# Laplacian along rows behind attention: from matrix products over interleaved rows to additions within a partition that holds eight consecutive rows

## What was changed

A partition p now holds rows 8p to 8p+7 of a batch. Rows 1 to 6 of a partition get lap_y from their neighbours in the same partition, by two operations of VectorE in react; rows 0 and 7 get it from one side product "lap" for a batch (four matmuls, one PSUM bank). The factor -2 of lap_y goes into ScalarE's scale. The loads and stores of x1, the homes of the rows and the reading of z_t by "attend" follow the new order. The plan of the side products is new: "react" stands in steps of its own, the two first "turn_du" of batch 0 stand in group 5, "rank" of batch 0 stands one step earlier, and for batch 1 the sum of the last heads and its transpose stand ahead of all "attend".

```diff
-ROW_ORDER = (2, 3, 0, 1)
-LAP_ORDER = (3, 2, 1, 0)
+ROW_ORDER = (3, 0, 1, 2)
+REACT_AT = {(NG + 1, 6): 3, (NG + 1, 7): 0, (NG + 1, 9): 1, (NG + 1, 11): 2}
+REACT_BEHIND = {("x", 2): 1, ("second", 0): 2}
...
+    top, end = eye.copy(), eye.copy()
+    top[0, 0] = end[P - 1, P - 1] = 2
...
+        "edge_top": top, "edge_end": end, "from_above": np.eye(P, k=1), "from_below": np.eye(P, k=-1),
+        "line": SB * p[:, None] + np.arange(SB)[None, :],
...
-        ROUTE_PLAN = ([("lap", i) for i in LAP_ORDER] + [("turn_du", LAP_ORDER[0]), ("turn_du", LAP_ORDER[1])]
-                      + [(what, LAP_ORDER[k]) for k in range(2) for what in ("logits", "turn_du_next")]
-                      + [("logits", LAP_ORDER[2]), ("logits", LAP_ORDER[3]), ("rank", 0)])
+        ROUTE_PLAN = [("lap", 0), ("turn_du", ROW_ORDER[0]), ("turn_du", ROW_ORDER[1])]
+        for k_ in range(SB // 2):
+            ROUTE_PLAN += [("logits", ROW_ORDER[k_])] + [("turn_du", i_) for i_ in ROW_ORDER[k_ + 2:k_ + 3]]
+        ROUTE_PLAN.append(("rank", 0))
...
                 if n == NG + 1:
-                    for (what, i), s in zip(ROUTE_PLAN[0:4], (6, 8, 9, 11)):
+                    for (what, i), s in zip(ROUTE_PLAN[0:3], (8, 10, 11)):
                 if n == NG + 2:
-                    for (what, i), s in zip(ROUTE_PLAN[4:13], (1, 2, 3, 4, 5, 6, 7, 8, 10)):
+                    for (what, i), s in zip(ROUTE_PLAN[3:10], (1, 2, 3, 4, 5, 6, 9)):
...
-        LAST_PLAN = ([("attend", i, 1) for i in ROW_ORDER[0:2]] + [("sum", 0, 2 * NG - 1), ("turn_z", 0, 1)]
-                     + [("attend", i, 1) for i in ROW_ORDER[2:4]] + [(what, i, 1) for what, i in ROUTE_PLAN])
+        LAST_PLAN = ([("sum", 0, 2 * NG - 1), ("turn_z", 0, 1)] + [("attend", i, 1) for i in ROW_ORDER]
+                     + [(what, i, 1) for what, i in ROUTE_PLAN])
-        EARLY = [("x", 0, 3), ("first", 0, 1), ("x", 1, 0), ("h", 0, 2), ("first", 1, 2), ("x", 2, 0), ("second", 0, 2),
-                 ("h", 1, 2), ("first", 2, 2), ("x", 3, 0), ("second", 1, 2), ("h", 2, 1), ("first", 3, 1), ("x", 4, 0),
-                 ("second", 2, 0), ("h", 3, 1), ...
+        EARLY = [("x", 0, 3), ("first", 0, 1), ("x", 1, 0), ("h", 0, 2), ("first", 1, 1), ("x", 2, 0), ("second", 0, 2),
+                 ("h", 1, 2), ("first", 2, 2), ("x", 3, 0), ("second", 1, 2), ("h", 2, 0), ("first", 3, 1), ("x", 4, 0),
+                 ("second", 2, 0), ("h", 3, 0), ...
...
-                         x.rearrange("b (i p) d -> p b i d", p=P)).then_inc(x1_in, 16)
+                         x.rearrange("b (p i) d -> p b i d", p=P)).then_inc(x1_in, 16)
...
                 elif what == "attend":
-                    pe.wait_ge(z_turned, 2 * b + (1 if i >= 2 else 2))
+                    pe.wait_ge(z_turned, 2 * b + 2)
                     for k in range(2):
-                        at_ = (2 * i + k) * P
-                        ins = t_.matmul(bank[:, k * D:(k + 1) * D], z_t[0:DH + 1, at_:at_ + P], wo_rows[:],
+                        ins = t_.matmul(bank[:, k * D:(k + 1) * D],
+                                        z_t[0:DH + 1].rearrange("d (p i) -> d i p", i=SB)[:, 2 * i + k], wo_rows[:],
                                         start=True, stop=True)
                 elif what == "lap":
-                    read("attend", ROW_ORDER[1] if i == SB // 2 - 1 and ROW_ORDER[0] == i - 1 else ROW_ORDER[-1])
-                    for k in range(2):
-                        r = 2 * i + k
-                        terms = [("lap_first" if r == 0 else "lap_last" if r == SB - 1 else "lap_mid", r)]
-                        terms += [("lap_prev", r - 1)] if r else []
-                        terms += [("lap_next", r + 1)] if r < SB - 1 else []
+                    read("attend", ROW_ORDER[-1])
+                    for k, terms in enumerate(((("from_above", SB - 1), ("edge_top", 1)),
+                                               (("from_below", 0), ("edge_end", SB - 2)))):
...
                 elif what == "turn_du":
-                    read("lap", i)
+                    if i in (0, SB // 2 - 1):
+                        read("lap", 0)
+                    else:
+                        pe.wait_ge(reacted, b * SB // 2 + ROW_ORDER.index(i) + 1)
...
-                if what == "lap":
-                    react(b, i)
+                if what == "lap" and b:
+                    for pair in ROW_ORDER[0:2]:
+                        react(b, pair)
...
                 elif what == "lap":
-                    rows = du[:, b * SB + 2 * i:b * SB + 2 * i + 2]
+                    rows = du[:, b * SB:(b + 1) * SB:SB - 1]
...
             def react(b, i):
...
+                first, last = max(2 * i, 1), min(2 * i + 1, SB - 2)
+                own = slice(b * SB + first, b * SB + last + 1)
+                for side_ in (-1, 1):
+                    near = slice(own.start + side_, own.stop + side_)
+                    steps.do(v.scalar_tensor_tensor(out=du[:, own], in0=x1[:, near], scalar=z_cols[:, 1, b:b + 1],
+                                                    in1=du[:, own], op0=ALU.mult, op1=ALU.add))
                 dve.sem_inc(reacted, 1)
...
                 for s, uses in enumerate(at_):
+                    if (n, s) in REACT_AT:
+                        react(0, REACT_AT[n, s])
                     for use in uses:
                         side(*use)
...
+                if (what, t) in REACT_BEHIND:
+                    react(1, REACT_BEHIND[what, t])
```

More of the change, by code:

```diff
@@ L119 @@
 CONST_PARTS = [("sheared", JB), ("row", SB), ("identity", P), ("mask_qk", P), ("mask_kq", P), ("before", P),
-               ("lap_mid", P), ("lap_first", P), ("lap_last", P), ("lap_prev", P), ("lap_next", P),
+               ("edge_top", P), ("edge_end", P), ("from_above", P), ("from_below", P), ("line", SB),
                ("experts", E), ("tiles", SLOT_TILES), ("column", D), ("ones", P), ("partition", 1), ("rows", 1)]
@@ L143, in constants @@
         "before": p[:, None] < p[None, :],
-        "lap_mid": second, "lap_first": first, "lap_last": last, "lap_prev": prev, "lap_next": nxt,
+        "edge_top": top, "edge_end": end, "from_above": np.eye(P, k=1), "from_below": np.eye(P, k=-1),
+        "line": SB * p[:, None] + np.arange(SB)[None, :],
         "experts": np.broadcast_to(np.arange(E), (P, E)),
@@ L487, in warp_stages @@
             yield "project", 0
-        ROUTE_PLAN = ([("lap", i) for i in LAP_ORDER] + [("turn_du", LAP_ORDER[0]), ("turn_du", LAP_ORDER[1])]
-                      + [(what, LAP_ORDER[k]) for k in range(2) for what in ("logits", "turn_du_next")]
-                      + [("logits", LAP_ORDER[2]), ("logits", LAP_ORDER[3]), ("rank", 0)])
-        ROUTE_PLAN = [("turn_du", LAP_ORDER[LAP_ORDER.index(i) + 2]) if what == "turn_du_next" else (what, i)
-                      for what, i in ROUTE_PLAN]
+        ROUTE_PLAN = [("lap", 0), ("turn_du", ROW_ORDER[0]), ("turn_du", ROW_ORDER[1])]
+        for k_ in range(SB // 2):
+            ROUTE_PLAN += [("logits", ROW_ORDER[k_])] + [("turn_du", i_) for i_ in ROW_ORDER[k_ + 2:k_ + 3]]
+        ROUTE_PLAN.append(("rank", 0))
         def attention_plan():
@@ L703, in store_base @@
                 sp.wait_ge(x1_ready, SB * (b + 1))
-                sp.dma_start(results[P + b * S:P + (b + 1) * S].rearrange("(i p) d -> p i d", p=P),
+                sp.dma_start(results[P + b * S:P + (b + 1) * S].rearrange("(p i) d -> p i d", p=P),
                              x1[:, b * SB:(b + 1) * SB]).then_inc(base_stored, 16)
@@ L1367, in side @@
                 elif what == "attend":
-                    pe.wait_ge(z_turned, 2 * b + (1 if i >= 2 else 2))
+                    pe.wait_ge(z_turned, 2 * b + 2)
                     for k in range(2):
-                        at_ = (2 * i + k) * P
-                        ins = t_.matmul(bank[:, k * D:(k + 1) * D], z_t[0:DH + 1, at_:at_ + P], wo_rows[:],
+                        ins = t_.matmul(bank[:, k * D:(k + 1) * D],
+                                        z_t[0:DH + 1].rearrange("d (p i) -> d i p", i=SB)[:, 2 * i + k], wo_rows[:],
                                         start=True, stop=True)
                 elif what == "lap":
-                    read("attend", ROW_ORDER[1] if i == SB // 2 - 1 and ROW_ORDER[0] == i - 1 else ROW_ORDER[-1])
-                    for k in range(2):
-                        r = 2 * i + k
-                        terms = [("lap_first" if r == 0 else "lap_last" if r == SB - 1 else "lap_mid", r)]
-                        terms += [("lap_prev", r - 1)] if r else []
-                        terms += [("lap_next", r + 1)] if r < SB - 1 else []
+                    read("attend", ROW_ORDER[-1])
+                    for k, terms in enumerate(((("from_above", SB - 1), ("edge_top", 1)),
+                                               (("from_below", 0), ("edge_end", SB - 2)))):
                         for m, (name, row) in enumerate(terms):
```

(21 more changed lines are left out.)

## The computation

```python
# x: (2, 1024, 256); the attention is over the warped x, 16 heads, causal
x = x + attention(warp(x), ...)
def cond2(y, zX, zY, zR):                                   # dx = dy = 1
    yp_x = pad(y, ((0, 0), (0, 0), (1, 1)), mode='reflect')
    lap_x = yp_x[:, :, :-2] - 2.0 * y + yp_x[:, :, 2:]      # along a row
    yp_y = pad(y, ((0, 0), (1, 1), (0, 0)), mode='reflect')
    lap_y = yp_y[:, :-2, :] - 2.0 * y + yp_y[:, 2:, :]      # from row to row
    return zX * lap_x + zY * lap_y + zR * y * (1.0 - y)
def ffn(u):                                                 # 8 experts, 2 for each row
    logits = u @ W_router + b_router
    top_vals, top_idx = top_k(logits, 2)                    # softmax over the two
    for e in range(8):
        final += (relu(u @ W1[e] + b1[e]) @ W2[e] + b2[e]) * weight[e]
    return final
return x + ffn(cond2(x, ...))
```

## Baseline

| what | us |
|---|---|
| time, median of 3 | 967.61 (964.36 to 970.36) |
| the profiled execution: its own time | 970.7 |
| its span in the trace | 968.5 |
| PE busy | 730.9 (75% of the span) |
| DVE busy | 514.0 (53%) |
| ACT busy | 359.5 (37%) |
| POOL busy | 312.0 (32%) |
| chain that ended last: PE / DVE / DMA / issue | 56% / 16% / 13% / 6% |
| mean granted TensorE clock | 0.894 of full speed |

### Profiler output for the unedited kernel

One profiled execution on the slowest core, in us unless ns is written; L12 is line 12 of the kernel. 1 busy time (PEld: TensorE's weight loads), 2 busy tenths in 40 slices (PEclk: granted clock), 3 DMA queues, 4 the chain that ended last, 5 costly groups with the idle time before them and its releaser, 6 DMA issues.

```text
span 968.5 us, 13622 instructions
## 1 busy us (share of the span) xinstructions
PE 730.9 (75%) x4035; PEld 438.5 (45%) x4035; DVE 514.0 (53%) x1052; ACT 359.5 (37%) x912; POOL 312.0 (32%) x292
## 2 busy tenths in 40 slices
PE   0251222365579889889999998998889999999993
PEld 0241111132224333534445443775656666666663
DVE  6163555697666675577787772556323333333330
ACT  0122333353358645455464566122212222222220
POOL 0113455495698933100200025105311122111221
PEclk9965555596699999999999998999989999999997
DMA  8597888689763304989801005959869999899961
GB/s 275 172 320 264 275 291 301 224 296 331 195 225 111 110 22 134 310 262 347 294 1 45 1 26 173 337 172 288 291 188 299 297 295 296 285 378 312 294 175 15
DMA packets 136206, 216.13 MB, mean 223 GB/s; under 512 B 10357, under 2 KB 102058, under 8 KB 135978
## 3 DMA queue, kind: packets, MB, share of 16 engines
q1 hardware_dynamic: 114808, 150.78, 47.7%
q0 software_dynamic: 16784, 61.51, 20.2%
q10 hardware_dynamic: 4546, 3.08, 1.0%
HBM read 160.87 MB, written 56.37 MB: 224 GB/s over the span
## 4 chain that ended last, share of the span: by engine, by line
PE 56%; DVE 16%; DMA 13%; issue 6%; POOL 4%; ACT 3%; SPq 1%; POOLq 0%; ACTq 0%; DVEq 0%
PE psum L1478 14%; PE psum L1494 14%; DVE arena L1720 7%; PE psum L1419 5%; PE psum L1248 5%; PE psum L1433 4%; PE psum L1485 3%; DMA arena<-table,tap_col 3%; DMA arena<-qk_rows 2%; DMA table<-arena 2%; POOL arena L874 2%; PE psum L1382 2%; POOL pairs_x L1009 1%; PE psum L1261 1%; DMA padded<-zeros 1%
## 5 line engine op out<-in xcount | busy, mean ns | idle before, releaser
L1171 ACT ACTIVATE arena<-psum 128x512 f32<-128x512 f32 (+3 forms) x384 | 170.5, 492 | 129.5 <-PE psum L1438 90.4
L1720 DVE TENSOR_REDUCE arena<-psum 128x2 f32<-128x1024 f32 (+2 forms) x192 | 176.3, 955 | 63.3 <-PE psum L1254 47.4
L1220 ACT ACTIVATE arena<-psum,b_cols 128x128 f32<-128x128 f32 x312 | 84.7, 382 | 260.5 <-PE psum L1485 260.5
L1494 PE MATMUL psum<-arena 128*128 128x256 f32 x624 | 144.6, 386 | 6.0 <-ACT arena L1220 6.0
L1478 PE MATMUL psum<-arena 128*128 128x512 f32 x312 | 144.6, 607 | 2.1 <-issue 2.1
L1248 PE MATMUL psum<-arena 96*128 96x512 bf16 (+3 forms) x384 | 108.5, 348 | 31.8 <-DMA arena<-qk_rows 17.1
L1494 PEld LDWEIGHTS psum<-arena 128*128 128x128 f32 x624 | 118.0, 194 | 22.4 <-issue 7.2
L1433 PE MATMUL psum<-arena 99*128 99x512 bf16 (+3 forms) x384 | 113.6, 333 | 15.3 <-ACT arena L1171 9.5
L2034 DVE COPY arena<-psum 128x1024 f32<-128x1024 f32 x39 | 47.7, 1224 | 100.5 <-PE psum L1478 100.2
L1478 PEld LDWEIGHTS psum<-arena 128*128 128x128 f32 x312 | 57.9, 196 | 61.4 <-issue 61.4
L1419 PE MATMUL psum<-arena 128*32 128x512 f32 (+3 forms) x768 | 82.8, 503 | 0.5 <-ACT arena L1171 0.5
(11 more groups left out here) (215 smaller groups left out, 986.9 us busy)
## 6 DMA issues: line engine op xcount, KB each, us to landing
arena<-L_ffn_W SPq DMA_DIRECT2D x78, 1024.0 KB, 6.2
pairs_x<-zeros SPq DMA_DIRECT2D x4, 4160.0 KB, 25.7
arena<-qk_rows SPq DMA_DIRECT2D x16, 768.0 KB, 11.3
table<-arena SPq DMA_DIRECT2D x20, 384.0 KB, 9.9
qk_rows<-arena SPq DMA_DIRECT2D x16, 384.0 KB, 5.6
arena<-pairs_x SPq DMA_DIRECT2D x39, 130.0 KB, 5.2
qk_rows<-arena SPq DMA_DIRECT2D x16, 256.0 KB, 5.8
padded<-arena SPq DMA_DIRECT2D x2, 1328.0 KB
```

The costliest lines, as they stand in the source:

```text
L1171: nc.scalar.activation(probs[at % 2][h][:, q0:512], banks[turn % SCORE_BANKS][:, q0:512], ACT.Exp, scale=DH ** -0.5).then_inc(exp_done, 1)
L1220: ins = nc.scalar.activation(hidden_t[:, f], banks[3 + f // 4][:, (f % 4) * P:(f % 4 + 1) * P], ACT.Relu, bias=b1_cols[:, bass.ds(e, 1), f])
L1494: ins = t_.matmul(banks[5][:, 0:D], hidden_t[:, f], w2_slot[u][:, f], start=f == 0, stop=f == FC - 1)
L1720: return v.reduce_max(part[:, 2 * pair:2 * pair + 2, qb], psum[:, first:first + 2, 0:keys], AX_X)
```

## Measured

The edit cost 2.2% of the run time.

| | us |
|---|---|
| before, median | 969.49 |
| after, median | 991.58 |
| ratio | 1.0221 (1.0185 to 1.0256) |

The kernel became about 21 us slower.

What follows compares the result with a forecast made beforehand. The prediction took TensorE to bound both places where the change acts, late attention and the first expert tiles. Its terms, -4 - 4.8 + 3 + 1 - 1, came near -6 us, giving 961.5 us, range 953 to 969.

Steps and rivals of the forecast that it cites:

- TensorE's products lay on the path: Late attention groups and first expert tiles: lap_y products stand on the chain that ended last; TensorE loses some 18 us there.
- the 8.8 us counted there: First expert tiles: TensorE's work taken off the path for batch 1, of which about 4 us are given back.
- The size of what stays: Four lap_y matmuls for each batch remain on TensorE, put at about 1 us.
- VectorE would give back only about 5 of 9 us in group 5: Attention group 5: TensorE comes to wait for VectorE, so about 4 of 9 us are kept as gain.
- the +2.5 us of VectorE: VectorE's net added work for each batch: eight additions at 4.8 us less three dropped PSUM readings at 2.25 us.
- the half clock costs about 1 us in all: New gaps of TensorE are followed by transposes at half speed, costing about 1 us more.
- the first expert tiles would still gain about 1 us, -4.8 + 3 + 1: First expert tiles: 4.8 us gained from products, about 3 lost to the exposed sum and transpose, about 1 to new gaps.
- the -4.8: First expert tiles: gain kept from TensorE's removed products, 8.8 us less about 4 given back waiting for VectorE.
- an earlier rank saves 1 us: Plan of the side products: an earlier rank saves about 1 us.
- The strongest way to the other side: VectorE's backlog delays group 6's maxima; exposed sum and gaps half-clock the first tile; near 972 us, no separate chance given.

## Looking back

### Why the prediction was wrong

The prediction was 961.5 us, 953 to 969, with 0.07 for slower by over 1%; measured were 991.6 against 969.5 us.

**Main cause.** lap_y moved from TensorE onto VectorE, whose list is run in order and holds, in the same steps, the readings that let TensorE go on. Eight additions for each batch (four of 512 elements at 0.75 us and four of 256 at 0.49 us, 5.0 us) stand ahead of row maxima in group 5 and of the reading of lap among the first expert tiles. Without these additions the changed kernel took 530.9 us from group 4 of attention to the end, with them 545.7 us. Of these 14.8 us, 3.3 lie in the last expert tile and the end, where no addition stands; about 11 are theirs, 6.4 in group 5 and 4.9 ahead of the eleventh tile. The second part is the new plan, 6.0 us in groups 6 and 7. The whole loss from group 4 on is 545.7 - 529.3 = 16.4 us.

**That TensorE's products lay on the path: right in group 5 alone.** With TensorE's products for both batches cut to 16 of 44 in the kernel before and nothing put on VectorE, the time fell by 0.61% (0.41 to 0.81), 5.3 us for 12.4 us of TensorE's busy time. Group 5 gave back 4.4 us of 5.6. The first expert tiles gave back 1.0 us up to the start of the eleventh, with waits of 1.63 and 1.62 us for VectorE's readings of lap, so hardly any of the 8.8 us counted there lay on the path. The size of what stays was off too: the four products of a batch take 1.9 to 2.0 us, not 1 us, since each stands in the trace as two matmuls.

**That VectorE would give back only about 5 of 9 us in group 5: this step failed.** The prediction saw that VectorE becomes what TensorE waits for, and still booked a gain of 4 us there; measured is a loss of 3.2 us (44.0 to 47.2). Without the additions the group takes 40.8 us, a gain of 3.2 us, so the form of the sum was right for react as it had been. But the +2.5 us of VectorE was mis-sized for this group and taken as small beside TensorE's 9 us: VectorE's busy time there rose by 4.5 us (34.2 to 38.7), as copies of two turn_du came into the group as well (1.4 us). And the additions cost 6.4 us there, more than their own 5.0 us: TensorE's waits of over 0.9 us for row maxima there are 2.00, 1.06, 2.13 and 1.86 us with them, 0.95 and 1.62 us without.

**That the half clock costs about 1 us in all: mis-sized.** Waits of 2.00, 2.13 and 1.86 us in group 5 came with a granted clock of 0.91 for the group, some 8.5 us at 1.2 GHz, where the group had run at 2.4 GHz throughout before and does so again without the additions. At half speed 8.5 us do the work of 4.3, so it may have cost up to 4.3 us here, an estimate. It is a consequence of the waits for VectorE. With products that nobody reads put into the gaps, the clock of the group was 0.97 and the group took 49.2 us, so a better clock alone did not bring the time back; what those products cost is not separated from it.

**That the first expert tiles would still gain about 1 us, -4.8 + 3 + 1: failed.** The stretch behind attention lost 7.0 us, 5.4 of them by the start of the eleventh tile. The exposed sum of the last heads and the clock behind it were seen about rightly: waits of 1.82 and 0.92 us, the first tile's first product at half speed (6.4 us, before 5.2), and the second tile starts 3.5 us later than before. What failed is the -4.8: TensorE's missing products gave nothing back. In this stretch the additions cost 4.9 us up to the eleventh tile. TensorE waited 2.00 us for the reading of lap behind react, a wait that is gone without the additions, and 2.78 us for a copy of turn_du, of which 2.57 us stay without them. The layout alone, with that sum exposed and 16 products for a batch still on TensorE, lengthened the stretch by 1.5 us (371.3 to 372.8).

**That an earlier rank saves 1 us: failed.** The new plan cost 6.0 us in groups 6 and 7. VectorE's choice of the experts (3.8 us), moved two steps ahead, stands in front of row maxima, and its places and tile lists, moved one step ahead, stand in front of a sum of heads; TensorE waits 3.01 and 1.71 us. With the plan of the kernel before and all of the new work, both groups are back at 40.2 and 27.1 us, exactly as before, and the kernel took 985.1 against 970.2 us.

**The strongest way to the other side** named a backlog of VectorE and half clock, and both came, at 991.6 in place of 972 us: it left the plan out, and it saw the delayed maxima in group 6 and no loss in group 5.

**Left open.** By the time of the whole kernel the additions are worth less than by the trace: without them it took 983.1 us against 971.5 for the kernel before, with them 989.4 against 970.2. The kernel without them spent 450.2 us up to group 4, the changed kernel with the same program there 441.7 us, 7.0 of the 8.5 us ahead of attention; why is not known, so the cost of the additions is read from group 4 on. The layout alone cost 0.44% (0.15 to 0.72) in time, and its trace shows none of that from group 4 on.

The additions are priced by their fixed part as well. Half of the elements take 0.49 in place of 0.75 us: 0.27 us for 256 elements, which leaves about 0.22 us that do not shrink with the size, an estimate from these two sizes. The Trainium skill, "VectorE: DVE Perf Modes", section on the TRN2 errata, says that an operation from SBUF pays a fixed cost for each instruction beside its elements, and gives (N + 151) / 0.96 ns for an addition of two fp32 tensors, 691 ns for 512. This trace has 683 ns for the product of two fp32 tensors of that size, which agrees to about 1%.

### What to carry to other kernels

Before work moves from a busy engine to a less busy one, write down for each step what both engines do in it: an engine at 78% of a stretch (34.2 of 44.0 us here) may have no slack in the steps that count, and a task on it that was hidden under the other engine's task is uncovered when that task goes. In an engine that runs its list in order, a short task that releases another engine should not stand behind a long one that nobody waits for yet. Moving such a long task "earlier" can cost more than it saves.

### What the hardware showed that was not expected

Filling a gap of TensorE with products that nobody reads brought the granted clock of the group from 0.91 to 0.97 and no time at all: 989.9 us for the kernel, 989.4 without them, and group 5 at 49.2 us in place of 47.2. A wait of 2 us can cost the clock for the work behind it: in the changed kernel the eight transposes at 639.4 us, behind a wait of 2.00 us, took 1.6 us, and the eight at 640.8 us 1.9 us, with the granted clock at 1.2 GHz from 639.7 to 643.2 us, against 1.03 us for eight at 625.1 us.
